# Four changes at once to a four-layer graph kernel: the second adjacency turned on VectorE, constant products in the ending, sums of squares with 128 columns, a projection block moved

**Profile.** The page is one execution under the profiler, slowest core; times in us unless marked ns, Lnnn a source line. Parts: engine busy times, 40 slices in busy tenths (PEclk is TensorE's granted clock), DMA queues, the critical chain, the costliest instruction groups (busy, mean ns, idle before and its releaser), DMA issues.

```text
span 498.9 us, 8519 instructions
## 1 busy us (share of the span) xinstructions
PE 467.2 (94%) x3016; PEld 377.0 (76%) x3016; DVE 360.6 (72%) x1198; ACT 224.7 (45%) x421; POOL 290.4 (58%) x402
## 2 busy tenths in 40 slices
PE   8987999999999999999999999999999999997891
PEld 5665768967798769967689668978689686894791
DVE  2678639787796778787586778977577867975566
ACT  3443475344832566334652557334744348503011
POOL 1263658466964488365755578554864558645522
PEclk9999999999999999999799999999889999999687
DMA  7660004100160004200150001500024001000002
GB/s 244 173 212 2 1 2 155 57 1 0 44 212 1 0 11 152 94 1 1 43 195 17 1 0 49 206 1 1 28 90 138 0 2 44 0 2 1 0 23 63
DMA packets 32752, 28.29 MB, mean 57 GB/s; under 512 B 4041, under 2 KB 24774, under 8 KB 32710
## 3 DMA queue, kind: packets, MB, share of 16 engines
q1 hardware_dynamic: 32710, 27.75, 17.2%
HBM read 23.55 MB, written 4.19 MB: 56 GB/s over the span
## 4 chain that ended last, share of the span: by engine, by line
PE 73%; DVE 11%; ACT 8%; issue 3%; DMA 2%; POOL 2%; SPq 0%; POOLq 0%; DVEq 0%; ACTq 0%
PE bank L641 11%; PE bank L499 10%; PE bank L517 8%; PE bank L584 6%; PE bank L550 6%; PE bank L492 5%; PE bank L757 4%; PE bank L776 4%; ACT hT L902 3%; ACT sqT L904 3%; PE bank L653 3%; PE bank L525 3%; PE bank L561 3%; PE bank L534 3%; DVE x L1129 3%
## 5 line engine op out<-in xcount | busy, mean ns | idle before, releaser
L584 PE MATMUL bank<-w,hT 128*128 128x128 f32 x512 | 66.1, 277 | 2.4 <-ACT hT L949 2.4
L550 PE MATMUL bank<-aggT,w 128*128 128x512 f32 x128 | 64.4, 628 | 0.0
L499 PE MATMUL bank<-adjT,x1s 128*128 128x512 f32 (+2 forms) x144 | 61.3, 547 | 3.1 <-DVE x1s L1313 3.1
L584 PEld LDWEIGHTS bank<-w,hT 128*128 128x128 f32 x512 | 60.8, 192 | 3.0 <-ACT hT L949 3.0
L641 PE MATMUL bank<-vs,adjT 128*128 128x128 f32 x512 | 61.3, 275 | 0.0
L641 PEld LDWEIGHTS bank<-vs,adjT 128*128 128x128 f32 x512 | 59.3, 192 | 0.0
L949 ACT ACTIVATE hT<-hT,rmsc 128x512 f32<-128x512 f32 x64 | 42.7, 713 | 34.5 <-DVE hT L1124 34.3
L877 ACT ACTIVATE adjT<-bank 128x512 f32<-128x512 f32 x64 | 38.0, 596 | 39.5 <-PE bank L492 39.5
L902 ACT ACTIVATE hT<-bank,b1c 128x512 f32<-128x512 f32 x56 | 39.9, 712 | 23.3 <-PE bank L550 23.3
L1561 POOL TENSOR_TENSOR x1b<-x,bl 128x512 f32<-128x512 f32 x16 | 27.9, 1743 | 36.8 <-DVE x L1308 36.8
L517 PE MATMUL bank<-adjT,xin 128*128 128x384 f32 (+2 forms) x192 | 48.1, 381 | 0.0
(11 more groups left out here) (147 smaller groups left out, 945.4 us busy)
## 6 DMA issues: line engine op xcount, KB each, us to landing
adjn_both<-adj SPq DMA_DIRECT2D x15, 1024.0 KB, 7.8
xin<-x SPq DMA_DIRECT2D x16, 256.0 KB, 7.8
out<-yout SPq DMA_DIRECT2D x16, 256.0 KB, 2.6
adjn_both<-adj SPq DMA_DIRECT2D x2, 512.0 KB, 5.2
gw<-L_gnn_W SPq DMA_DIRECT2D x1, 640.0 KB
gw<-L_gnn_W SPq DMA_DIRECT2D x5, 128.0 KB
w<-L_gnn_W SPq DMA_DIRECT2D x2, 256.0 KB, 5.5
con<-shape_constants SPq DMA_DIRECT2D x1, 268.5 KB, 9.1
```

The costliest lines, as they stand in the source:

```text
L499: last = mm(bank[3 + s][:, lo * P:hi * P], x1s[r][s][:, j, :], adjT[r][s][:, j, lo * P:hi * P], start=(j == 0), stop=(j == NB - 1))
L550: mm(hidden_bank(s, k)[:, :], w1[:, k * P:(k + 1) * P], aggT[s][:, :], start=True, stop=True).then_inc(hid_ps, 1)
L584: last = mm(b[:, i * P:(i + 1) * P], hT[s][:, k, i * P:(i + 1) * P], w2[:, k, :], start=(k == 0 and i == 0), stop=(k == HB - 1 and i == NB ...
```

**Timings so far.**

| what | value |
|---|---|
| median of 3 runs | 501.54 us (500.67 to 503.69) |
| profiled execution, its own time | 500.9 us |
| span of the profiled execution | 498.9 us, mean granted TensorE clock 0.966 |
| PE busy | 467.2 us (94%) |
| DVE, POOL, ACT busy | 360.6 (72%), 290.4 (58%), 224.7 us (45%) |
| DMA | 28.29 MB, 57 GB/s mean |
| chain that ended last | PE 73%, DVE 11%, ACT 8%, issue 3% |
| granted clock in 48:107, 107:166, 166:225, 225:284 | 1.00, 1.00, 1.00, 0.94 |
| granted clock in 284:343, 343:402, 402:460, 460:470, 470:480 | 1.00, 0.94, 1.00, 0.74, 0.57 |
| mean of one 128x128 matmul, L534 | 276 ns |

**Reference program.**

```python
# layer 0: neighbours, two projections with an RMS norm between them
agg = epsilon * x + einsum('bnm,bmd->bnd', adjacency, x)
h = agg @ W1 + b1                                  # 128 -> 512
h = silu(h * rsqrt(mean(square(h), -1) + eps) * w) # sums of squares per node
out = h @ W2 + b2                                  # 512 -> 128
x = layernorm(x + out)
# layer 1: adjacency scaled by its row sums
d = (adj.sum(-1) + 1e-5) ** -0.5
x = layernorm(x + (d[:, None] * adj * d[None, :]) @ (x @ weight) + bias)
# layer 2: five groups of the first 25 nodes, two small graph convolutions each, fused by softmax weights
# layer 3: s_out from adj.sum(1), s_in from adj.sum(2)
x = layernorm(x + softplus(xn @ W_self + ((I - s_out * adj * s_in) @ xn) @ W_neigh))
```

**Patch.** The second graph of each pair (s = 1) is loaded twice: in rows as before, for the row sums and the degrees, with the nodes of a graph assigned to partitions in another order, and in runs of 32 rows by 128 columns into a new tile adjR, which VectorE transposes in blocks of 32x32 straight into adjT (`turn`). TensorE's transposes and ScalarE's evictions for that graph go; ScalarE instead reads adjT once for the column sums (`column_sums`, its copy goes to sqT, which isn't needed yet). The row sums of that graph are taken in two halves. The sums of squares multiply with a 128x128 tile of 0.5 and take one column of each block. In the ending TensorE issues five products of constants, of 512 or 256 columns, into a bank that nothing reads. In every pair `project0(1, 1)` is issued ahead of `transpose_rest(1)`. In the first pair the joint matrices and the second graph's hidden rows come later.

```diff
+            def runs(g, a):
+                return adj[g, :, :].rearrange("(r p) (a c) -> a p r c", p=Q, a=QB)[a]
+            def load_runs(q, g):
+                for a in range(QB):
+                    sp.dma_start(adjR[part(a), :, :], runs(g, a)).then_inc(run_in[q], 16)
+            def load_rows(q, g):
+                for a in range(QB):
+                    sp.dma_start(adjn[1][part(a), :, :], rows(adj, g, a)).then_inc(adj_in[q][1], 16)
...
 # TensorE
                 for i in range(NB):
-                        last = mm(bank[4][:, 2 * i:2 * i + 1], sqT[s][:, 0, i * P:(i + 1) * P], ones[:, :],
+                        last = mm(bank[4][:, i * P:(i + 1) * P], sqT[s][:, 0, i * P:(i + 1) * P], warm[:, 0:P],
                                   start=True, stop=True)
...
                 for j in range(NB):
                     if one and not first:
-                        if j >= early[1]:
-                            transpose_adjacency(1, j)
                         neighbours0(0, j)
...
+                    pe.wait_ge(tz_sb, 2 * u)
+                    keep_busy(1, NODES // 2, 1)
                     project1(1, 1)
...
                     last.then_inc(hg_ps, 1)
+                    if not one:
+                        keep_busy(1, NODES, 1)
...
                     last.then_inc(vgT_ps, 1)
+                    if not one:
+                        keep_busy(1, NODES // 2, 1)
...
                     last.then_inc(vg_ps, 1)
+                    if not one:
+                        keep_busy(1, NODES // 2, 1)
...
                     last.then_inc(og_ps, 1)
+                    if not one:
+                        keep_busy(1, NODES, 1)
...
                     project0(1, 0)
+                if one:
+                    project0(1, 1)
                 if two_:
                     transpose_rest(1)
-                if one:
-                    project0(1, 1)
...
 # ScalarE
+                def column_sums(js=range(NB)):
+                    act.wait_ge(turn_sb, t + 1)
+                    for j in js:
+                        A(sqT[1][:, j, :], adjT[q][1][:, j, :], ACT.Identity,
+                          accum_out=sums[q][:, 1, 1, j:j + 1]).then_inc(colsum_sb, 1)
...
 # VectorE
+                def turn():
+                    dve.wait_ge(run_in[q], 16 * QB * (h + 1))
+                    V.transpose(adjT[q][1][:, :, :].rearrange("p k (b a c) -> p a b k c", b=NB, a=QB),
+                                adjR[:, :, :].rearrange("p (a b) (k c) -> p a b k c", b=NB, c=Q)).then_inc(turn_sb, 1)
...
+                elif one:
+                    turn()
+                    row_sums(0)
+                    row_sums(1, 0, 2)
...
                     l1_residual(0)
+                    row_sums(1, 2, NB)
                     l1_residual(1)
```

More of the change, by code:

```diff
@@ L25 @@
 GI = NG * JOINTS
+Q = 32
+QB = P // Q
+RUNS = NODES // Q
 GROUPS = [list(range(25)), [0, 1, 2, 3, 4, 5, 6, 7, 8], [0, 9, 10, 11, 12, 13, 14],
@@ L229, in build @@
         tr_ps = sem("tr_ps")
+        run_in = [sem(f"run_in_{q}") for q in range(2)]
+        turn_sb = sem("turn_sb")
+        colsum_sb = sem("colsum_sb")
         agg_ps = sem("agg_ps")
@@ L396, in graph, with rows, part, load_x1 @@
                 return tensor[bass.ds(g, 1), :, :].rearrange("o (k p) m -> p (o k) m", p=P)
-            def load(q, s, g):
-                sp.dma_start(adjn[s][:, :, :], graph(adj, g)).then_inc(adj_in[q][s], 16)
-                sp.dma_start(xin[q][s][:, :, :], graph(x, g)).then_inc(x_in[q][s], 16)
+            def rows(tensor, g, a):
+                return tensor[g, :, :].rearrange("(a k p) m -> a p k m", a=QB, p=Q)[a]
+            def runs(g, a):
+                return adj[g, :, :].rearrange("(r p) (a c) -> a p r c", p=Q, a=QB)[a]
+            def part(a):
+                return slice(a * Q, (a + 1) * Q)
+            def load_runs(q, g):
+                for a in range(QB):
+                    sp.dma_start(adjR[part(a), :, :], runs(g, a)).then_inc(run_in[q], 16)
+            def load_x1(q, g):
+                for a in range(QB):
+                    sp.dma_start(xin[q][1][part(a), :, :], rows(x, g, a)).then_inc(x_in[q][1], 16)
+            def load_rows(q, g):
+                for a in range(QB):
+                    sp.dma_start(adjn[1][part(a), :, :], rows(adj, g, a)).then_inc(adj_in[q][1], 16)
+            def load(q, g):
+                sp.dma_start(adjn[0][:, :, :], graph(adj, g)).then_inc(adj_in[q][0], 16)
+                sp.dma_start(xin[q][0][:, :, :], graph(x, g)).then_inc(x_in[q][0], 16)
+                load_runs(q, g + 1)
+                load_x1(q, g + 1)
+                load_rows(q, g + 1)
             sp.dma_start(con[:, 0:P], consts[:, 0:P]).then_inc(ident_in, 16)
@@ L412, in _ @@
                 sp.dma_start(epsc[:, :], row(l0_eps, 1)).then_inc(eps_in, 16)
-                sp.dma_start(adjn[1][:, :, :], graph(adj, 1)).then_inc(adj_in[0][1], 16)
+                load_runs(0, 1)
                 sp.dma_start(w1[:, :], l0_w1).then_inc(w1_in, 16)
                 sp.dma_start(b1c[:, :], l0_b1.rearrange("(k p) -> p k", p=P)).then_inc(w1_in, 16)
-                sp.dma_start(xin[0][1][:, :, :], graph(x, 1)).then_inc(x_in[0][1], 16)
+                load_x1(0, 1)
                 sp.dma_start(con[:, P:], consts[:, P:]).then_inc(con_in, 16)
+                load_rows(0, 1)
                 for dst, src in l0_loads:
@@ L423, in _ @@
             sp.wait_ge(deg_ps, 1)
-            sp.wait_ge(rowsum_sb, 2)
-            for s in range(2):
-                load(1, s, 2 + s)
+            sp.wait_ge(rowsum_sb, 3)
+            sp.wait_ge(turn_sb, 1)
+            load(1, 2)
             def store(g, pair, s):
                 sp.wait_ge(y_sb, 4 * (2 * pair + s + 1))
-                sp.dma_start(graph(out, g), yout[s][:, :, :]).then_inc(y_out[s], 16)
+                if s == 0:
+                    sp.dma_start(graph(out, g), yout[0][:, :, :]).then_inc(y_out[0], 16)
+                else:
+                    for a in range(QB):
+                        sp.dma_start(rows(out, g, a), yout[1][part(a), :, :]).then_inc(y_out[1], 16)
             def load_and_store(t, q):
                 sp.wait_ge(ahA_sb, t)
-                for s in range(2):
-                    load(q, s, 2 * t + s)
+                load(q, 2 * t)
                 for s in range(2):
@@ L444, in _ @@
                     store(2 * pair + s, pair, s)
-            for s in range(2):
-                sp.wait_ge(y_out[s], 16 * PAIRS)
+            sp.wait_ge(y_out[0], 16 * PAIRS)
+            sp.wait_ge(y_out[1], 16 * QB * PAIRS)
         @block.tensor
@@ L452, in _, with keep_busy @@
             tp = nc.tensor.transpose
-            def keep_busy(n, width=NODES):
+            def keep_busy(n, width=NODES, at=7):
                 for _ in range(n):
-                    mm(bank[7][:, 0:width], warm[:, 0:P], warm[:, 0:width], start=True, stop=True)
+                    mm(bank[at][:, 0:width], warm[:, 0:P], warm[:, 0:width], start=True, stop=True)
             pe.wait_ge(warm_sb, 1)
@@ L472, in body, with transpose_adjacency @@
                 r = 1 - q
-                def transpose_adjacency(s, j):
-                    first = isinstance(t, int) and t == 0
-                    if s == 0 and j == 0 and first:
+                def transpose_adjacency(j):
+                    if j == 0 and first:
                         pe.wait_ge(adj_half_in, 16)
-                    if s == 0 and j == (NB // 2 if first else 0):
+                    if j == (NB // 2 if first else 0):
                         pe.wait_ge(adj_in[q][0], 16 * h + 16)
[L481 to L484, removed]
+                    if j >= 2:
+                        pe.wait_ge(adjT_sb, 4 * t + j - 1)
                     elif three:
@@ L504, in neighbours0 @@
                 def neighbours0(s, j):
-                    if first:
-                        pe.wait_ge(adjT_sb, 4 * s + j + 1)
+                    if s == 0 and first:
+                        pe.wait_ge(adjT_sb, j + 1)
+                    elif s == 0 and j == 0:
+                        pe.wait_ge(adjT_sb, 4 * t + 4)
                     elif j == 0:
-                        pe.wait_ge(adjT_sb, 4 * a(s))
+                        pe.wait_ge(turn_sb, t + 1)
                     if j == 0:
-                        pe.wait_ge(x_in[q][s], 16 * h + 16)
+                        pe.wait_ge(x_in[q][s], (16, 16 * QB)[s] * (h + 1))
                         if s == 0 and two_:
@@ L555, in sum_squares @@
                     pe.wait_ge(sqsum, a(s))
-                    if first and s == 0:
-                        pe.wait_ge(ones_sb, 1)
                     if s:
@@ L655, in self3 @@
                     last.then_inc(self_ps, 1)
[L658 to L661, removed]
+                early = EARLY if isinstance(t, int) and t == 1 else 0
+                for j in range(early):
+                    transpose_adjacency(j)
                 if not one:
@@ L692, in body @@
```

(101 more changed lines are left out.)

42 lines of the change are left out of this document (23 added, 19 removed).

**After the run.** The kernel now needs 2.7% less time.

The changed kernel takes 488.54 us (median of 4, 487.54 to 490.35) against 502.62 us before (500.67 to 504.74): a ratio of 0.9734, 95% interval 0.9693 to 0.9775. The profiled execution took 490.35 us, span 488.4 us, mean granted clock 0.974.

The account below looks back on a forecast made before the run. TensorE was taken to bound the steady part. Gains of 14 (transposes), 3.5 (moved block), 3.5 (clock) and 4 (ending), less 3 (waits) and 1 (first pair), made about 21 us: 480 us, between 469 and 492.

Parts of the forecast that it names:

- the new waits: In the pairs: 3 us taken off the gain for waits made by VectorE's about 47 us in a pair of about 54.
- the falls: In the pairs: about 7 us at the lower clock level in each of two windows; fuller columns may end them, gaining 3.5 us.
- Four transposes take 0.44 us, so 1.76 us a pair.: TensorE's queue: the second graph's sixteen transposes leave it, priced by successive starts; 14 us gained in eight pairs.
- The turn costs a row sum's 2277 ns on VectorE: VectorE in the pairs: transposing 2,048 elements a partition takes as long as the row sum, 2277 ns, to be tested.
- The strongest way to the other side: VectorE's turn takes 9 us a pair, VectorE's 54 us sets the pair, time near 510 us; slower by over 1%: 0.04.
- The moved projection block gains 0.5 us a pair: TensorE in the pairs: it can fill the 0.68 us wait ahead of L598's second block; 3.5 us in seven pairs.
- The sums of squares cost nearly nothing: TensorE: a one-column matmul already takes 249 ns, a full one 276.
- The constant products give back 4 us of the ending.: In the ending, 470:480, the clock is 0.57; constant products fall into TensorE's waits and may give back 4 us.
- The first pair gains 1 us less than the others.: The first pair, tied to its loads, gives 1 us less than counted.
- off the path: Loads: the matrix is read twice, one more MB a pair, claimed to be off the path; no time counted.

**Why the prediction was right, and its gain half again too large.**

The forecast was 480 us (469 to 492), about 21 us less; 488.54 us was measured, 14.1 us less. Two gains make the outcome. The first is the main one forecast: TensorE bounds the pairs, sixteen transposes a pair left its queue, and the pair went from 56.6 to 54.9 us, 12.0 us over seven pairs. The second is the clock, forecast at half its size: its falls in two pairs (6.6 us in the profiled execution) are gone. Of that, 5.5 us were given back in the first body and 2.6 us in the ending, in the profiled executions; that makes 10.5 us there and 14.1 us in the medians.

How much of the 14.1 us is whose was measured by taking parts away. With sums of squares 128 columns wide as the only change, the kernel took 494.0 us against 503.04, 9.0 us less; its six full pairs show no fall and are 6.1 us shorter together. With all parts but the turn, its loads and its order in the first body, it took 494.17 us: the turn adds 5.6 us net, after what it costs the first body. With all parts but the wide sums it took 489.93 us, so the turn ends the falls as well. The larger part of the measured gain can thus be had from the clock alone, which either part gives back.

That the time fell into the range is in part luck: two terms failed by more than 6 us each, and two others, the new waits and the falls, were too careful by about 3 us each.

Step by step:

- *Four transposes take 0.44 us, so 1.76 us a pair.* Right: with the transposes put back the pair was 1.61 us longer. A mean of 276 ns would have said 4.4 us a pair. Successive starts carried the price of these overlapping matmuls, and the mean did not.
- *The turn costs a row sum's 2277 ns on VectorE, and new waits take 3 us.* The first half is right: 2304 ns. The second was too careful: VectorE rose to 46.46 us in a pair of 54.87, and TensorE's idle time is 0.78 us a pair, 0.79 with the transposes put back, so the turn made no new wait. (The 47 us of VectorE that were forecast for a pair start from the 44.90 us of a window of 59 us; a pair of before had 43.9.) The strongest way to the other side, a turn of 9 us, did not come.
- *The moved projection block gains 0.5 us a pair by filling a wait of 0.68.* Mis-sized: 0.18 us a pair (56.68 us without the move, 56.50 with it), 1.3 us in seven. The wait went, but 0.45 us of it came back one block later, before the value products, which wait for VectorE's next result. The row showed where TensorE waited, not when VectorE would be done.
- *The sums of squares cost nearly nothing, and their fuller columns may end the falls of the clock, half of 7 us.* The cost is right, 0.1 us a pair. All 6.6 us of the falls went. The reason was only half right: wide sums of squares alone end them (494.0 us against 503.04 for the kernel before), but with one-column sums in the changed kernel there were none either (489.93 us, pairs of 54.8 us). Each part suffices, and together they are paid once. Why removing transposes ends them was not settled; that a shift in time is enough is not excluded, since four of the six pairs before ran the same instructions without a fall.
- *The constant products give back 4 us of the ending.* This is one step that failed, by 6.6 us: the ending grew by 2.6 us. (Of that 1.6 us are a fall of the clock in that one execution, and the ending without the change took 51.42 and 50.14 us in two traces; a gain of 4 us is excluded all the same.) The sum read TensorE's clock and not GpSimd's order. In the ending the change also moves GpSimd's degree sums in between the scales that the last layer's rows need, 3.8 us, and TensorE waited 4.57 us for them. Without the constants the time was 487.69 us, the same; with the degree sums moved behind those scales and the constants kept it was 484.56 us, 4 us less. The ending is then 48.70 us, 2.7 us shorter than before the change; how much of that is the clock and how much the order was not separated.
- *The first pair gains 1 us less than the others.* The other failed step, by 6.3 us: 0.8 us of gain were counted (1.76 less 1) and 5.5 us were lost. The second graph, now loaded in runs for the turn and again in rows, keeps the DMA engines busy for 0.96 of the first body (0.60 before). TensorE lost the transposes that had filled its time and idled 4.70 us, for a bias loaded behind the runs; the clock fell in that wait, and the first projections took 6.10 us instead of 3.70. A second fall followed. Loading the first weights ahead of the runs only moved the wait to the runs (487.93 us). What the loads cost by themselves and what the new order of work in the first body costs was not separated. The prediction had called the extra megabyte "off the path", which is true of the pairs, whose loads are issued 15 to 25 us ahead of their use, and false of the first body, where TensorE and VectorE waited for them.

The Trainium skill, "VectorE: DVE Perf Modes", section "The three transpose paths", says that VectorE's transpose works on 32x32 blocks only and gives 311 ns for a 128x128 tile in bf16. The kernel is built on such blocks, its loads laying out the rest, and no run here tries larger ones. For float32 this trace shows 2304 ns for the worth of sixteen such tiles in one instruction, 144 ns each.

**What to carry to other kernels.**

Price what leaves a pipelined TensorE by the distance between successive starts, and before counting a regained clock, look at the engine that TensorE then waits for: here the time went straight into a wait for GpSimd, whose order the same change had altered. A doubled load was free here in a steady state that loads 15 us and more ahead, and cost 5.5 us in the first body, where there is no earlier work to load behind. Parts that cure the same ill, here the wide sums and the missing transposes, are not to be added up.

**What the runs showed of the hardware.**

The doubled load cost more engine time than its bytes say. DMA queue rows of the page, packets, MB and share of sixteen engines' span, before:

```profile
q1 hardware_dynamic: 32710, 27.75, 17.2%
```

and after:

```profile
q1 hardware_dynamic: 50758, 36.15, 34.7%
```

8.4 MB more doubled the engines' time (17.2% of 498.9 us is 86 us, 34.7% of 488.4 us is 169 us). The new transfers read pieces of 512 bytes, or write 32 partitions at a time. The two traces tell these apart. Before, each load of a pair writes 128 partitions; the first window moves 2 KB rows, the second mostly 512-byte ones:

```profile
196.00:198.00 2.00, 2.00 (x20) 2.00 (x19) 1.97 (x4) 0.16 (x1) 1.92 (x3) 1.00 1.05 380
198.00:199.00 1.00, 1.00 (x9) 0.90 (x8) 1.00 (x4) 1.00 (x2) 1.00 (x1) 1.00 1.14 306
```

After, with 32 partitions a transfer; the first window moves 512-byte pieces, the second mostly 2 KB rows:

```profile
201.00:205.00 4.00, 3.55 (x33) 3.34 (x32) 3.87 (x16) 2.00 (x3) 2.04 (x7) 1.00 1.25 184
207.00:211.00 4.00, 4.00 (x38) 4.00 (x37) 1.46 (x10) 2.09 (x3) 1.21 (x2) 1.00 1.01 192
```

So 2 KB rows fall from 380 to 192 GB/s when a transfer writes 32 partitions, and small pieces are not needed for that. 512-byte rows on 128 partitions move at 306. The Trainium skill, "DMA: Bandwidth & Descriptors", section "Specifications", puts the smallest transfer for line rate at 512 bytes; here a stretch of mostly 512-byte rows reached 306 of the 380 GB/s of 2 KB rows, so the trace agrees within a fifth, and the size is not what halves the rate.

GpSimd's power grows with its columns: 0.70 us for 2, 1.32 for 6 and 2.91 for 16, over 128 partitions, in the ending.
